# EM weighted sums as four matmuls with masked diagonal blocks, and the mixture constant on VectorE

## What was changed

The sums of the EM step, over all pixels, of responsibility times feature go to PE. The 32 chunks are taken in four groups of eight. For each group one matmul has the 8 x 16 features of the group as its 128 weight columns and the responsibilities of the two components in the same eight chunks as 16 moving columns; the four accumulate in 16 columns of the small bank. In the 128 x 16 result only the entries whose feature chunk is the responsibility's chunk are wanted: a mask `C_MC` picks them, a reduction over the chunks leaves one number per row and component, and a second mask `C_MF` spreads the rows over 16 feature columns, so that the old matmul with ones (L796 before, L801 now) sums over the partitions as before. The count of each component is a reduction of `resp` on DVE, and the column of ones in `feat` is gone. On PE the four matmuls stand between the 12th and the 13th tap matmul of the same step, behind a wait on the new semaphore `em_resp`; in the stage without convolution they stand behind the output matmuls. The mixture constant moves from POOL to DVE, as four operations between the reduction to `odds` and the clipped additions; POOL keeps the coefficients and `lterm` without the logarithms.

```diff
             for n, (ky, kx) in enumerate(TAPS):
                 if ky == 0 and TAPS[n - 1][0] != 0:
+                    if between is not None:
+                        between()
                     pe.wait_ge(halo, g + 1)
...
+                    def block_sums():
+                        pe.wait_ge(em_resp, EM_ITERS * (j - 1) + em + h + 1)
+                        for q in range(GROUPS):
+                            m = pe.matmul(ps[:, PS_SMALL, SM_BLK:SM_BLK + N * GC]
+                                          .rearrange("p (n c) -> p n c", n=N),
+                                          feat[:, GC * q:GC * (q + 1), :].rearrange("p c f -> p (c f)"),
+                                          resp[:, :, GC * q:GC * (q + 1)],
+                                          start=q == 0, stop=q == GROUPS - 1)
+                        m.then_inc(em_blk, 1)
...
                     if phase == "iterate" and not do_conv:
+                        block_sums()
                         mixture_sums()
```

On POOL:

```diff
                 pool.tensor_tensor(cdiff[:, :], coef[:, 1, :], coef[:, 0, :], ALU.subtract)
                 pool.drain().then_inc(em_coef, 1)
-                pool.wait_ge(em_logs, e + 1)
-                pool.tensor_tensor(lterm[:, :, 0:K], lterm[:, :, 0:K], logs[:, :, 0:K], ALU.add)
-                pool.tensor_scalar(lterm[:, :, K], logs[:, :, K], -2.0, float(K * np.log(2 * np.pi)),
-                                   ALU.mult, ALU.add)
...
-                pool.tensor_scalar(lconst[:, :], ldiff[:, 0:1], 0.5, None, ALU.mult)
-                pool.drain().then_inc(em_const, 1)
```

On DVE:

```diff
                 red(odds[:, :], terms)
-                dve.wait_ge(em_const, e + 1)
+                dve.wait_ge(em_logs, e + 1)
+                tt(lsum[:, :, :], lterm[:, :, :], logs[:, :, :], ALU.add)
+                tt(ldiff[:, :], lsum[:, 0, :], lsum[:, 1, :], ALU.subtract)
+                red(lconst[:, :], ldiff[:, 0:K])
+                stt(lconst[:, :], lconst[:, :], 0.5, ldiff[:, K:K + 1], ALU.mult, ALU.subtract)
...
-                for n in range(N):
-                    dve.tensor_tensor(prod[:, n, :, :], f_kc,
-                                      resp[:, n, :].unsqueeze(1).to_broadcast([P, FEAT, CHUNKS]), ALU.mult)
-                dve.drain()
-                red(part[:, :, :], prod[:, :, :, :]).then_inc(em_part, 1)
+                dve.drain().then_inc(em_resp, 1)
+                dve.tensor_reduce(part[:, :, 2 * K], resp[:, :, :], AX.X, ALU.add)
+                dve.wait_ge(em_blk, e + 1)
+                tt(blk[:, :, :], ps[:, PS_SMALL, SM_BLK:SM_BLK + N * GC].rearrange("p (n c) -> p n c", n=N),
+                   cst[:, C_MC:C_MC + GC].unsqueeze(1).to_broadcast([P, N, GC]), ALU.mult)
+                red(bsum[:, :], blk[:, :, :])
+                tt(part[:, :, 0:2 * K], cst[:, C_MF:C_MF + 2 * K].unsqueeze(1).to_broadcast([P, N, 2 * K]),
+                   bsum[:, :].unsqueeze(2).to_broadcast([P, N, 2 * K]), ALU.mult).then_inc(em_part, 1)
```

More of the change, by code:

```diff
@@ L70 @@
 C_SEL = 736
-C_ALL = C_SEL + G
+C_MC = C_SEL + G
+C_MF = C_MC + 8
+C_ALL = C_MF + 2 * K
 UP = (2 * HC) / (HC - 0.5)
 PS_CONV, PS_T, PS_UP, PS_GRAM, PS_SMALL = 0, 1, 3, 4, 7
-SM_SUM, SM_Y1, SM_Y2 = 256, 320, 328
+SM_SUM, SM_BLK, SM_Y1, SM_Y2 = 256, 296, 320, 328
+GROUPS = 4
+GC = CHUNKS // GROUPS
 def shape_constants():
@@ L112, in shape_constants @@
     c[np.arange(P), C_SEL + np.arange(P) // 2] = 1
+    c[np.arange(P), C_MC + np.arange(P) // (2 * K)] = 1
+    c[np.arange(P), C_MF + np.arange(P) % (2 * K)] = 1
     return c
@@ L165, in build @@
         mean_w = sb("mean_w", [P, TILES, K])
-        feat = sb("feat", [P, CHUNKS, FEAT])
+        feat = sb("feat", [P, CHUNKS, 2 * K])
         dmean = sb("dmean", [P, K])
-        prod = sb("prod", [P, N, FEAT, CHUNKS])
+        prod = sb("prod", [P, CHUNKS, 2 * K])
+        blk = sb("blk", [P, N, GC])
+        bsum = sb("bsum", [P, N])
         mu = sb("mu", [P, N, 2 * K])
@@ L177, in build @@
         lterm = sb("lterm", [P, N, K + 1])
+        lsum = sb("lsum", [P, N, K + 1])
         ldiff = sb("ldiff", [P, K + 1])
@@ L245, in build @@
         em_coef = sem("em_coef")
-        em_const = sem("em_const")
         em_logp = sem("em_logp")
         em_exp = sem("em_exp")
+        em_resp = sem("em_resp")
+        em_blk = sem("em_blk")
         em_part = sem("em_part")
@@ L406, in _ @@
             pool.memset(ones[:, :], 1.0)
-            pool.memset(feat[:, :, 2 * K], 1.0)
             pool.memset(stage[:, CR, :], 0.0)
+            pool.memset(lterm[:, :, K:K + 1], 0.0)
             for p in range(2):
@@ L610, in _, with conv_taps @@
                 pe.sem_inc(free)
-            def conv_taps(j, t, u, h, phase, do_out):
+            def conv_taps(j, t, u, h, phase, do_out, between=None):
                 g = STEPS * j + S * t + 2 * u + h
@@ L776, in step @@
                         mixture_mean(j - 1)
+                    def block_sums():
[7 more added lines that the diff above has]
+                        m.then_inc(em_blk, 1)
                     if do_conv and not made_early(j, phase):
-                        conv_taps(j, t, u, h, phase, do_out)
+                        conv_taps(j, t, u, h, phase, do_out, block_sums if phase == "iterate" else None)
                     if phase == "start":
@@ L1029, in em_expect @@
                 dve.wait_ge(em_coef, e + 1)
-                terms = prod[:, 0, :, :].rearrange("p f c -> p (f c)")[:, 0:CHUNKS * 2 * K] \
-                    .rearrange("p (c f) -> p c f", f=2 * K)
+                terms = prod[:, :, :]
                 tt(terms, f_ck[:, :, 0:2 * K], cdiff[:, :].unsqueeze(1).to_broadcast([P, CHUNKS, 2 * K]),
```

## What the kernel has to compute

```python
for _ in range(EM_ITERS):
    diff2 = ((data[:, :, None, :] - mu[:, None, :, :]) ** 2 / var[:, None, :, :]).sum(-1)
    logdet = jnp.log(var).sum(-1)
    logp = -0.5 * (diff2 + logdet[:, None, :] + k * log2pi) + jnp.log(wts)[:, None, :]
    resp = jax.nn.softmax(logp, axis=2)
    Nk = resp.sum(1)
    mu = jnp.einsum('bpn,bpk->bnk', resp, data) / Nk[..., None]
    ex2 = jnp.einsum('bpn,bpk->bnk', resp, data ** 2) / Nk[..., None]
    var = jnp.maximum(ex2 - mu ** 2 + EPS, EPS)
    wts = Nk / P
```

## Baseline

| what | value |
|---|---|
| runs shown | 2815.03, 2816.44, 2822.42 us |
| median | 2816.44 us |
| the profiled execution's own time | 2820.66 us |
| its span, first to last instruction | 2818.9 us |
| mean granted clock of PE | 0.835 of full speed |
| busy, PE / DVE / ACT / POOL | 78% / 57% / 46% / 30% of the span |
| DMA | 806.58 MB in q1, 74.6% of 16 engines' span |
| chain that ended last, by engine | PE 43%, DVE 24%, issue 13%, DMA 8%, DVEq 7% |

### Its profile

The page is one execution under the profiler, slowest core; times in us unless marked ns, Lnnn a source line. Parts: engine busy times, 40 slices in busy tenths (PEclk is TensorE's granted clock), DMA queues, the critical chain, the costliest instruction groups (busy, mean ns, idle before and its releaser), DMA issues.

```text
span 2818.9 us, 35575 instructions
## 1 busy us (share of the span) xinstructions
PE 2187.6 (78%) x9881; PEld 1308.5 (46%) x9881; DVE 1599.9 (57%) x2832; ACT 1308.4 (46%) x1710; POOL 847.9 (30%) x1481
## 2 busy tenths in 40 slices
PE   8986779877997779877997789777987787445544
PEld 3366324434554345444653446443644455334433
DVE  0063461577547762677457762777357754887343
ACT  5530243545555455454554554545455454333333
POOL 0000121343333422333234332333233423444332
PEclk9985798888898888988898888888898888677777
DMA  6620144987889878987889787887798887667898
GB/s 256 261 97 0 75 174 169 340 306 308 319 333 343 323 304 320 345 309 307 335 328 351 293 326 315 340 322 303 314 354 318 328 324 279 255 244 280 315 327 329
DMA packets 109825, 808.07 MB, mean 287 GB/s; under 512 B 10880, under 2 KB 10880, under 8 KB 11392
## 3 DMA queue, kind: packets, MB, share of 16 engines
q1 hardware_dynamic: 109696, 806.58, 74.6%
HBM read 538.10 MB, written 268.44 MB: 286 GB/s over the span
## 4 chain that ended last, share of the span: by engine, by line
PE 43%; DVE 24%; issue 13%; DMA 8%; DVEq 7%; POOLq 2%; POOL 1%; ACT 1%; SPq 1%; ACTq 0%
PE ps L811 18%; PE ps L629 17%; DMA out<-xres 7%; DVE xres L1162 7%; DVE logp L1036 4%; DVE prod L838 4%; PE ps L640 4%; DVEq L1166 3%; DVE part L851 3%; DVE prod L1048 3%; DVEq L1050 2%; DVE odds L851 2%; PE ps L796 1%; PE ps L772 1%; PE ps L745 1%
## 5 line engine op out<-in xcount | busy, mean ns | idle before, releaser
L629 PE MATMUL ps<-xin,taps 128*64 128x512 f32 (+1 forms) x4608 | 1083.0, 624 | 12.0 <-DMA xin<-x 11.4
L1162 DVE SCALAR_TENSOR_TENSOR xres<-ps,scale,xres 128x1024 f32<-128x1024 f32 (+2 forms) x768 | 675.0, 924 | 469.2 <-PE ps L811 323.2
L811 PE MATMUL ps<-interp,pairs 128*128 128x256 f32 (+1 forms) x2304 | 694.7, 474 | 198.5 <-DVE xres L1162 106.9
L811 PEld LDWEIGHTS ps<-interp,pairs 128*128 128x128 f32 x2304 | 568.4, 262 | 313.1 <-issue 198.4
L478 POOL TENSOR_TENSOR interp<-cst 128x2048 f32<-128x2048 f32 x128 | 476.1, 3719 | 657.9 <-PE ps L811 639.9
L629 PEld LDWEIGHTS ps<-xin,taps 128*64 128x64 f32 x4608 | 339.5, 137 | 669.3 <-issue 667.0
L568 ACT ACTIVATE xres<-xres,shift 128x2048 f32<-128x2048 f32 x256 | 499.9, 1993 | 146.0 <-DMA xres<-x 145.8
L573 ACT ACTIVATE junk<-xin 128x2048 bf16<-128x2048 f32 x256 | 487.5, 1904 | 25.9 <-issue 18.3
L796 PE MATMUL ps<-part,ones 128*128 128x34 f32 x160 | 46.6, 384 | 336.5 <-DVEq L852 336.5
L557 ACT ACTIVATE resp<-logp 128x32 f32<-128x32 f32 x160 | 27.9, 221 | 593.4 <-DVEq L1038 593.4
L431 POOL TENSOR_TENSOR coef<-mu,ivar 128x16 f32<-128x16 f32 x80 | 17.6, 220 | 702.4 <-DVEq L856 702.4
(11 more groups left out here) (166 smaller groups left out, 1383.1 us busy)
## 6 DMA issues: line engine op xcount, KB each, us to landing
xin<-x SPq DMA_DIRECT2D x128, 2048.0 KB, 7.9
xres<-x SPq DMA_DIRECT2D x256, 1024.0 KB, 6.0
out<-xres SPq DMA_DIRECT2D x256, 1024.0 KB, 6.5
cst<-consts SPq DMA_DIRECT2D x1, 400.0 KB, 3.0
wg<-w_guide SPq DMA_DIRECT2D x1, 256.0 KB, 12.5
wgx<-w_guide_x SPq DMA_DIRECT2D x1, 256.0 KB, 11.1
wf<-w_fuse SPq DMA_DIRECT2D x1, 256.0 KB, 11.1
wd<-w_down SPq DMA_DIRECT2D x1, 18.0 KB, 2.9
```

The source lines that it names most:

```text
L629: mm = pe.matmul(half[:, :, 1:] if kx == 0 else half, taps[:, 2 * t + i, n, :], tap_input(h, i, ky, kx), start=n == 0, stop=n == len(TAPS) ...
L811: mm = pe.matmul(ps[:, PS_UP + pos // 4, (pos % 4) * W:(pos % 4 + n) * W], pairs[:, m, :], interp[:, pos:pos + n, :].rearrange("c r w -> c ...
L1162: m = dve.scalar_tensor_tensor(dst, up[:, pos * W:(pos + r1 - r0) * W], sc, dst, ALU.mult, ALU.add)
```

## Expected

DVE's late EM chain, delayed by POOL, was taken to bound the kernel. 60 x (20.47 - 18.6) = 112, plus 10 and 4, gave 126 us off 2820.66: 2694.7, stated as 2690 us for the median, range 2630 to 2800.

## On the chip

Run time went down by 4.1%.

| | before | after |
|---|---|---|
| median of four runs each, us | 2815.74 | 2698.99 |
| range, us | 2810.70 to 2822.42 | 2690.22 to 2711.03 |
| profiled execution, us (granted clock) | 2820.66 (0.835) | 2690.22 (0.873) |

The ratio of after to before is 0.9587, 95% interval 0.9545 to 0.9629: faster by 4.1%. The forecast was 2690 (2630 to 2800).

A forecast was written before the change was run, and what follows sets the result against it.

The forecast's parts named there:

- What bounded the kernel before: Full steps of 20.47 us: DVE's EM chain is late, held by POOL's L478 behind the constant; PE idles 5.90 us.
- The product under DVE's output operations: POOL's interp product moves under DVE's output operations at no cost; `prod` then meets one POOL copy and ends at +5.4.
- The constant on DVE: Four small DVE operations before L1036 add 1.04 us; responsibilities are out at +9.05 against +11.76.
- The sums on PE: Four matmuls amid the taps take 0.95 us, masks and return 1.2 us; 3.54 us of DVE products and reduction removed.
- The clock: PE's pause in the taps costs 1.70 us of half clock a step (bounds 0 and 5.48), 16.85 becoming 18.6.
- rivals 1 and 2: Rival 1: clock gives the gain back, 20.25 us a step, 2789 us, chance 0.30; rival 2: see the second rival.
- The transfers: Fourth rival: PE still waits as long for something else, such as DMA; 2808 to 2825 us, chance 0.03.
- The second rival: The clock never falls; PE and ACT set 16.9 to 17.6 us a step, 2588 to 2630 us, chance 0.10.
- The other twenty steps: Ten steps without convolution gain 1.0 us each, ten without output 0.4 each: 10 and 4 us.
- All four signs of being wrong: Responsibilities later than +9.4; last 12 passes over 4 us; PE waits at transposes for ACT; DMA waits at taps or residual operations.

The follow-up runs named there:

- busy pause: Four tap-shaped matmuls with zero weights added to PE's pause ahead of the sums, against the changed kernel; 2641.72 us, ratio to before 0.9356.
- with the constant on POOL: Against the changed kernel, mixture constant back on POOL behind the interp product, sums on PE ahead of the last tap; 2619.39 us, ratio to before 0.9302.

## Afterwards

### Why the prediction came out right

- **What bounded the kernel before.** Right: DVE's late chain, through POOL's constant ahead of the product. The order on POOL alone moved 117 us.
- **The product under DVE's output operations.** Right: these take 4.13 beside it, as in the earlier trace rows, and its move cost nothing. `prod` was to meet one copy and end at +5.4: +5.41.
- **The constant on DVE.** 1.04 taken; 0.97 from its first operation to L1045. Exp at +7.68 (7.65), the responsibilities for PE at +9.11 (9.15 with the wait).
- **The sums on PE.** 1.00 until the taps go on (0.95), the last taps at +10.11 (+10.1), L816 0.24 behind L801's start where 0.45 was taken. Full step 16.91 (16.9).
- **What the parts are worth.** The step that the prediction didn't take apart: it set 3.54 us of DVE work removed against 0.95 of PE work. The twelve passes that now stand behind the sums it did lay on the path of the full step, but it never took them off that gain. In a full step they use it up: 0.95 + 2.78 against 3.54 is a loss of 0.2. So the sums on PE, at this place, contributed nothing; the constant's move, by way of the product, all.
- **The clock.** Near in its mean, by luck, and wrong in its form. 1.70 was taken as the loss of every step to the clock, read from half-clocked output matmuls. In fact a step loses nothing, some 1.4 or some 3.2 to it (16.91, 18.33, 20.07): rivals 1 and 2 take turns, with steps between. The half clock lies on the sums and the last taps, and L816 is spared. And part of the 1.58 measured above 16.91 is not the clock at all: the 26 steps that kept it took 17.69, by waits for `xres` that the 1.70 didn't hold. The rule of the Trainium skill that the prediction weighed, on pauses between bursts of matmuls ("TensorE: Matmul & The Clock Gate", "Why this matters for your kernels"), agrees with the steps that fell, not with those that kept the clock. The busy pause shows the pause to be the cause of most of the falls; but after pauses alike in length (2.36 and 2.60 us) the clock stayed once and fell once, and at 1109.32 it stayed behind 2.61. What tells these apart is open.
- **The transfers.** The missing term. They were a rival only, and no term of the step. By the sizes of a step's transfers, 6.29 MB at the 350 GB/s of the earlier trace rows are 18.0 us, and the least mean of the six stretches with all of them was 17.75 (1065.0 us). Single stretches went lower, 174.93 us for ten steps in the changed kernel and 169.70 with the constant on POOL, so 17.75 is what these orders of loads and stores gave and no proven floor. The second rival, at 16.9 to 17.6, was not reached by a better clock alone (17.97 with the busy pause); with half of the `xres` loads gone as well, 17.04 showed.
- **The other twenty steps.** Without convolution 10 was taken and 17.2 came; the wait for `interp` there is 5.05 us instead of 8.81:

```profile
2340.03 5.57 PE L816 MATMUL ps<-interp,pairs 128*128 128x256 f32 x18 [5.05 <-POOL interp L470]
```

- Without output 4 gained was taken and 9.5 lost came. The sign was wrong, mainly by one term: the last taps run at the half clock in seven of ten steps there, 4.52 us where 2.78 were counted. 0.4 gained less these 1.7 are 1.3 lost in such a step; 0.95 is the mean.

```profile
333.23 4.52 PE L623 MATMUL ps<-xin,taps 128*64 128x512 f32 x12
```

All four signs of being wrong that the prediction names showed in part of the steps: the new sums at +9.66 (in the step of 1426.23), the last twelve passes at 5.36 us, PE's wait at the transposes (4.33 us), ACT's waits for `xres`.

The errors on the twenty steps come to 7.2 - 13.5 = -6.3 us, that on the full steps to +6.9 (118.9 against 112): they cancel, and the closeness of 2690 to 2699 owes something to that.

### What to carry to other kernels

Where an operation waits on one engine and something long stands behind it in program order, try first to swap the two: one swap on POOL was worth as much here as the whole change. A wait put into a run of matmuls belongs where what it waits for is already there; behind 32 of 36 passes it was worth some 80 us more than behind 24, with the same work. Before a gain is summed, work out what a step needs for its transfers, their bytes at the rates seen and the waits between them, since that can cap the gain of all the others.

### What was not expected of the hardware

Work that computes nothing made the kernel faster: 8 passes of zero weights a step, 138.3 us of PE in the run, raised the clock of the full stretches to 0.97 to 0.99 (0.87 to 0.98 in the changed kernel), and the ratio to before fell from 0.9587 to 0.9356. A wait for DMA can pay for itself: taking away 206 us of ACT's waits left the steps' time near where it was (1105.1 us against 1109.5), because the clock then fell in steps that the wait had spared.
